# A masked attention kernel on one core: the ramp without piecewise sums, the projection in two PSUM banks, sixteen sign rows on VectorE

## The chip, the core and the metric

The kernel runs on one NeuronCore of a Trainium2 chip. Its engines are TensorE (PE, matrix products; PEld is its weight load), VectorE (DVE), ScalarE (ACT), GpSimd (POOL) and SyncE (SP, which issues most of the transfers). Each runs its own list of instructions in order; semaphores join them. The metric is the device time of one execution in microseconds.

## The reference

`x` is 4096 x 128 in float32, `adj` a 4096 x 4096 matrix of 0 and 1.

```python
h = jnp.maximum(_layernorm(x, axis=-1), 0.0)
Wh = h @ W
s1 = Wh @ a1
s2 = Wh @ a2
e = jax.nn.leaky_relu(s1[:, None] + s2[None, :], negative_slope=0.2)
att = jnp.where(adj > 0, e, -9e15)
att = jax.nn.softmax(att, axis=1)
x = x + jax.nn.elu(att @ Wh)
```

The leaky relu has two branches, and exp(s1+s2) and exp(0.2(s1+s2)) are both products of a factor of the row and a factor of the column. So the kernel needs no exponential per edge. It needs for each edge only the sign of s1+s2, and two sums of scaled rows of Wh: one over the edges of the one sign, one over those of the other.

## The kernel before, in words

**Units.** The 4096 nodes are 32 slots of 128. Four slots are a group; there are G = 8 groups. In the first part (the ramp, group g = 0 to 7) the rows of Wh are made. In the second part the rows of the result are made, eight groups w again, each of four tiles b of 128 output rows, each tile in two halves of 16 slots. A half is called by its number r = 0 to 7 in its group: it costs 32 matmuls, `sum_a` (L957) and `sum_b` (L961) in turn, into the banks PA[b % 2] and PB[b % 2].

**The ramp, for each group.** VectorE takes the moments (`row_moments`, L396, `row_stats`, L401 and L403), GpSimd the power -0.5 (`invert_std`, L347). Groups 0 to 2 are normalised by VectorE (L409), groups 3 to 7 by GpSimd (L354, L358). TensorE turns the group (`turn_h`, L929) into the bank TP, ScalarE stores it with the relu (`store_hT`, L796), TensorE projects it (`project`, L939) into the bank PJ: 130 columns, the last two being s1 and s2. VectorE copies these two (`read_s12`, L446). ScalarE makes the column's two factors (`factors`, L810), VectorE scales the rows by them (`scale_rows`, L452) into a ring of three buffers, ScalarE rounds them to float16 (`high`, L815), GpSimd subtracts for the low part (L365). Both parts are Y, the matmuls' moving operand. ScalarE also makes the signs (L801, one instruction for a slot and the 512 output rows of a group).

**Masks.** `code_edges` (L420) turns a half of a tile of `adj` into bytes V. `mask_b` (L428) takes the signs from it into BT, and `mask_a` (L432) leaves the rest in V. In the ramp the first four halves (tiles 0 and 1 of group 0) are masked and summed group by group as the rows become ready: `ramp_masks` (L439, L441) on VectorE and `ramp_sums` (L957, L961) on TensorE, two groups behind.

**Behind the ramp** come halves 4 to 7 of group 0 with some work of once: the turn of s1 and of the largest and smallest s2 (L995, L996), the choice of the path (L540 to L552), the mean of all rows (L1025, L695), the last eight sign rows of group 1 on VectorE (`last_signs`, L535). `add_sums` (L561) on VectorE reads a tile's two banks and counts `sums_read`; half r of tile b waits for that count before it writes the banks again (L1003). Then a loop runs over groups 1 to 6, and group 7 follows.

**What sets the order.** All five lists are written out by hand; nothing is planned or reordered. V and BT have four buffers, so `code_edges` of half r waits for the sums of half r - 4, and a tile of `adj` is loaded anew when its two halves are coded.

Of the kernel before, what the change touches and what calls it, by code (L numbers as in the profile page):

```python
# [6 lines left out]
def build(nc, x, adj, adjT, W, a1, a2, out):  # L7
# [8 lines left out]
    B = 4  # L16
# [16 lines left out]
    RAMP = 4  # L33
# [26 lines left out]
    DVE_SIGNS = 8  # L60

# [5 lines left out]
    with ctx:  # L67
# [152 lines left out]
        ramp_bt = sem("ramp_bt")  # L220
        ramp_at = sem("ramp_at")
# [114 lines left out]
        def _(pool):  # L336
# [13 lines left out]
            def normalise(w):  # L350
                h = h_sb[:, w % HR]
                if w >= HR:
                    pool.wait_ge(h_transposed, w - HR + 1)
                pool.tensor_tensor(h, x_sb[:, slots(w), :], mv[:, slots(w), 0:1].to_broadcast([P, B, D]),  # L354
                                   ALU.subtract).then_inc(centred, 1)
                pool.wait_ge(centred, w - FIRST_POOL + 1)
                pool.wait_ge(rstd_ready, w + 1)
                pool.tensor_tensor(h, h, per_slot(rstd[:, slots(w)], D), ALU.mult).then_inc(h_pool_ready, 1)  # L358

            for w in range(FIRST_POOL):  # L360
                invert_std(w)
            for g in range(G):

                pool.wait_ge(high_ready, g + 1)
                pool.tensor_tensor(y_half(g, 1), prod[:, g % RING], y_half(g, 0), ALU.subtract).then_inc(y_ready, 1)  # L365
                if g + FIRST_POOL < G:
                    invert_std(g + FIRST_POOL)
                    normalise(g + FIRST_POOL)
# [23 lines left out]
        def _(dve):  # L392
# [12 lines left out]
            def normalise(w):  # L405
                dve.wait_ge(rstd_ready, w + 1)
                for b in range(B):
                    s = w * B + b
                    dve.tensor_scalar(h_sb[:, w % HR, b, :], x_sb[:, s, :], mv[:, s, 0:1], rstd[:, s:s + 1],  # L409
                                      ALU.subtract, ALU.mult).then_inc(h_dve_ready, 1)  # L410

            def code_edges(w, r, early):
                b, hf = part(w, r)
                if early and r < RT:
# [3 lines left out]
                if not early:  # L418
                    dve.wait_ge(half_summed, w * GH + r - R + 1)
# [10 lines left out]
            def mask_a(w, r):  # L430
                dve.wait_ge(bt_ready, w * GH + r + 1 - RAMP)
# [3 lines left out]
            def ramp_masks(g):  # L435
                dve.wait_ge(v_ready, RT * (g // (G // H) + 1))
                dve.wait_ge(signs_ready, (g + 1) * B)
                signs = T32[:, 1, slots(g), 0:RT * P // B].rearrange("p s (b q) -> p b s q", b=RT)
                dve.tensor_tensor(ramp_words(BT, g), ramp_words(V, g), signs, ALU.bitwise_and).then_inc(ramp_bt, 1)  # L439
                dve.wait_ge(ramp_bt, g + 1)  # L440
                dve.tensor_tensor(ramp_words(V, g), ramp_words(V, g), ramp_words(BT, g),  # L441
                                  ALU.bitwise_xor).then_inc(ramp_at, 1)

            def read_s12(g):
                dve.wait_ge(wh_done, g + 1)
                dve.tensor_copy(s12[:, slots(g), :], projected[:, :, D:D + 2]).then_inc(s12_ready, 1)  # L446

            def scale_rows(g):
# [3 lines left out]
                dve.tensor_tensor(out[:, :, :, 0:D], projected[:, :, 0:D].unsqueeze(2).to_broadcast([P, B, 2, D]),  # L452
                                  out[:, :, :, D:C].to_broadcast([P, B, 2, D]), ALU.mult).then_inc(prod_ready, 1)

# [28 lines left out]
            dve.tensor_scalar(shift[:, 2:3], shift[:, 0:1], ALPHA, LOG_SCALE, ALU.mult, ALU.add).then_inc(shift_ready, 1)  # L483
            read_s12(0)
            row_moments(2)
            scale_rows(0)
            row_stats(2)
            code_edges(0, 0, True)
            normalise(2)

            for g in range(G):

                if g:
                    ramp_masks(g - 1)
                if g and g + FIRST_POOL < G:
                    row_moments(g + FIRST_POOL)
                if g == 1:
                    dve.wait_ge(row_done, 2)
                    dve.tensor_copy(s1row[:, GC:2 * GC], PR[:, :]).then_inc(row_stored[1], 1)
                if g + 1 < G:  # L500
                    read_s12(g + 1)
                    if g == 0:
                        row_moments(FIRST_POOL)
                    if g + FIRST_POOL < G:
                        row_stats(g + FIRST_POOL)
                    scale_rows(g + 1)
# [610 lines left out]
```

## Time and profile before

| | us |
|---|---|
| median of 3 runs (299.27 to 300.5) | 300.13 |
| the profiled execution | 299.52 |
| its span, first to last instruction | 297.8 |
| busy: PE, DVE, ACT, POOL | 260.3, 256.6, 191.6, 50.7 |
| mean granted TensorE clock | 0.95 of full |

The page of the profile gives busy shares by engine and by fortieth of the span, the chain of waits that ended last, and groups of instructions by line. A matmul's row gives its own duration, 0.27 us at full clock, while the next begins 0.11 us later; so the steps between starts are the cost, not the durations. The granted clock has two levels: 1.00 is 2.4 GHz and 0.50 is 1.2 GHz.

### The profile page before, as it was taken

How to read it: one execution, taken by the hardware profiler on the slowest of the kernel's cores; microseconds unless marked ns; L12 is line 12 of the kernel's file. 1: busy time of each engine (PE TensorE's matmuls, PEld its weight loads, DVE VectorE, ACT ScalarE, POOL GpSimd, SP SyncE). 2: the span in 40 equal slices, each digit the busy share in tenths (PEclk: the TensorE clock that was granted, in tenths of full speed). 3: DMA queues.
4: the chain of work that ended last, by engine and by line, in shares of the span. 5: the costliest groups of instructions: out<-in, count | busy, mean ns of one | idle time of the engine just before them, and what ended most of it. 6: DMA issues, size and time to landing. Idle time of an engine off the chain costs nothing.

```text
span 297.8 us, 6300 instructions
## 1 busy us (share of the span) xinstructions
PE 260.3 (87%) x2160; PEld 219.4 (74%) x2160; DVE 256.6 (86%) x501; ACT 191.6 (64%) x337; POOL 50.7 (17%) x44
## 2 busy tenths in 40 slices
PE   3738567759939999999999999999999999999991
PEld 1516345538837888888888888888888888888881
DVE  4889998698578998799789978997899799879983
ACT  3446559948988777777777877787778777201110
POOL 2169779532000001000100100010001000100000
PEclk9975968979986999999999999999999999999998
DMA  7997770025959788878887887779698878500000
GB/s 251 422 435 310 277 258 32 0 70 215 357 173 370 266 333 328 310 262 335 328 304 260 326 313 288 282 289 327 264 313 313 299 269 319 249 1 2 35 21 23
DMA packets 7524, 73.16 MB, mean 246 GB/s; under 512 B 902, under 2 KB 1556, under 8 KB 3028
## 3 DMA queue, kind: packets, MB, share of 16 engines
q1 hardware_dynamic: 6624, 69.47, 62.2%
q0 software_dynamic: 736, 3.42, 3.3%
q8 instruction: 9, 0.15, 0.2%
q10 hardware_dynamic: 148, 0.07, 0.1%
q14 instruction: 7, 0.06, 0.1%
HBM read 70.85 MB, written 2.11 MB: 245 GB/s over the span
## 4 chain that ended last, share of the span: by engine, by line
PE 74%; DVE 15%; ACT 4%; issue 3%; DMA 1%; POOL 1%; ACTq 1%; DVEq 0%
PE PA L957 37%; PE PB L961 37%; DVE V L441 3%; ACT T_mem L801 2%; DVE stats L396 2%; DVE BT L439 2%; DVE scratch L409 2%; DVE WhM L452 2%; DVE V L420 1%; DMA BT<-in_W 1%; POOL rstd L347 1%; ACT WhM L810 1%; DVE T_mem L535 1%; DVE WhM L561 0%; ACT Y L815 0%
## 5 line engine op out<-in xcount | busy, mean ns | idle before, releaser
L957 PE MATMUL PA<-Y,V 128*128 128x258 f16 x1024 | 234.5, 277 | 12.7 <-DVE V L441 8.0
L961 PE MATMUL PB<-Y,BT 128*128 128x258 f16 x1024 | 234.3, 278 | 0.0
L801 ACT ACTIVATE T_mem<-s1row,s (+1 forms) x248 | 156.0, 709 | 2.1 <-issue 1.3
L957 PEld LDWEIGHTS PA<-Y,V 128*128 128x128 fp8e4 x1024 | 102.1, 100 | 30.3 <-POOL Y L365 8.8
L961 PEld LDWEIGHTS PB<-Y,BT 128*128 128x128 fp8e4 x1024 | 100.7, 98 | 16.7
L420 DVE TENSOR_SCALAR V<-adj_sb 128x2048 uint8<-128x2048 int32 x64 | 79.7, 1246 | 16.1 <-PE PB L961 16.1
L841 ACT ACTIVATE WhM<-PB,E 128x258 f32<-128x258 f32 x32 | 15.2, 474 | 56.6 <-PE PB L961 56.6
L428 DVE TENSOR_TENSOR BT<-V,T_mem 128x512 int32<-128x512 int32 x60 | 41.0, 684 | 1.6 <-ACT T_mem L801 1.5
L383 POOL DMA_DIRECT2D out<-scratch x7 | 8.0, 1148 | 198.0 <-DVE scratch L595 198.0
L432 DVE TENSOR_TENSOR V<-V,BT 128x512 int32<-128x512 int32 x60 | 41.1, 684 | 0.2
L365 POOL TENSOR_TENSOR Y<-WhM,Y 128x1032 f16<-128x1032 f32 x8 | 17.6, 2201 | 4.0 <-ACT Y L815 4.0
L561 DVE SCALAR_TENSOR_TENSOR WhM<-PA,E,WhM 128x258 f32<-128x258 f32 x32 | 15.3, 479 | 2.5 <-PE PA L957 1.7
L939 PE MATMUL PJ<-Wext,T_mem 128*128 128x130 f32 x64 | 11.2, 328 | 7.2 <-ACT T_mem L796 7.1
L939 PEld LDWEIGHTS PJ<-Wext,T_mem 128*128 128x128 f32 x64 | 9.8, 230 | 9.6 <-ACT T_mem L796 9.5
L810 ACT ACTIVATE WhM<-s,shift 128x4 f32<-128x4 f32 x16 | 3.9, 293 | 17.6 <-DVE s L446 17.6
L929 PE MATMUL TP<-ident,scratch 128*128 128x128 f32 x32 | 6.9, 356 | 6.2 <-DVE scratch L409 4.3
L347 POOL TENSOR_TENSOR rstd<-veps,minushalf 128x4 f32<-128x4 f32 x8 | 9.0, 1127 | 16.6 <-DVE veps L403 16.4
L850 ACT ACTIVATE scratch<-scratch 128x128 f32<-128x128 f32 x4 | 1.2, 310 | 15.7 <-DVE scratch L617 15.7
L441 DVE TENSOR_TENSOR V<-V,BT 128x256 int32<-128x256 int32 x8 | 10.8, 1354 | 0.3
L929 PEld LDWEIGHTS TP<-ident,scratch 128*128 128x128 f32 x32 | 4.7, 179 | 8.7 <-DVE scratch L409 4.0
L452 DVE TENSOR_TENSOR WhM<-PJ,WhM 128x1024 f32<-128x1024 f32 x8 | 9.8, 1219 | 1.3 <-ACT WhM L810 1.1
L396 DVE BATCH_NORM_STATS2 stats<-x_sb 128x6 f32<-128x128 f32 x32 | 6.9, 274 | 3.4 <-DMA x_sb<-in_x 3.4
(89 smaller groups left out, 121.1 us busy)
## 6 DMA issues: line engine op xcount, KB each, us to landing
adj_sb<-in_adjT SPq DMA_DIRECT2D x30, 2048.0 KB, 7.7
adj_sb<-in_adjT SPq DMA_DIRECT2D x4, 1024.0 KB, 10.1
x_sb<-in_x SPq DMA_DIRECT2D x8, 256.0 KB, 4.1
out<-scratch POOLq DMA_DIRECT2D x7, 256.0 KB, 3.2
s1row<-s_rows POOLq DMA_DIRECT2D x1, 1536.0 KB, 7.6
out<-scratch SPq DMA_DIRECT2D x4, 64.0 KB, 2.6
BT<-in_W ACTq DMA_DIRECT2D x1, 64.0 KB, 3.2
BT<-in_a ACTq DMA_DIRECT2D x2, 0.5 KB
```

Source lines behind the costliest of these rows:

```text
L365: pool.tensor_tensor(y_half(g, 1), prod[:, g % RING], y_half(g, 0), ALU.subtract).then_inc(y_ready, 1)
L420: dve.tensor_scalar(V[:, r % R, :], adj_sb[:, b, hf * HC:(hf + 1) * HC], 0.0, float(EDGE), ALU.is_gt, ALU.mult).then_inc(v_ready, 1)
L428: dve.tensor_tensor(half_words(BT, r), half_words(V, r), signs, ALU.bitwise_and).then_inc(bt_ready, 1)
L432: dve.tensor_tensor(half_words(V, r), half_words(V, r), half_words(BT, r), ALU.bitwise_xor).then_inc(at_ready, 1)
L441: dve.tensor_tensor(ramp_words(V, g), ramp_words(V, g), ramp_words(BT, g), ALU.bitwise_xor).then_inc(ramp_at, 1)
L452: dve.tensor_tensor(out[:, :, :, 0:D], projected[:, :, 0:D].unsqueeze(2).to_broadcast([P, B, 2, D]), out[:, :, :, D:C].to_broadcast([P, B, ...
L561: dve.scalar_tensor_tensor(both[:, b, :], PA[b % 2][:, 0:2 * C], E[:, 0, bass.ds(w * B + b, 1)], partB[:, b, :], ALU.mult, ALU.add).then_i ...
L801: act.activation(T8[:, (w + 1) % 2, s, :], s1row[:, bass.ds(w * GC, GC)], ACT.Sign, bias=s12[:, s, 1:2]).then_inc(signs_ready, count)
L841: act.activation(partB[:, b, :], PB[b % 2][:, 0:2 * C], ACT.Copy, scale=E[:, 1, bass.ds(w * B + b, 1)]).then_inc(partB_ready, 1)
L939: t = nc.tensor.matmul(projected[:, b, :], hT[:, w * B + b, :], Wext[:, :], start=True, stop=True)
L957: return nc.tensor.matmul(PA[b % 2][:, 0:2 * C], fp8_slot(V, r, s % HS), Y[:, s, 0, :], start=s == 0, stop=s == S - 1)
L961: return nc.tensor.matmul(PB[b % 2][:, 0:2 * C], fp8_slot(BT, r, s % HS), Y[:, s, 1, :], start=s == 0, stop=s == S - 1)
```

## The change

- `ramp_masks` and `ramp_sums` are gone. The first four halves are coded, masked and summed whole, as the others, in the order (0,0), (1,0), (0,1), (1,1); their coding and masks stand in VectorE's list at g = 3 to 6 and behind the last scaling, their sums in TensorE's list behind the last projection.
- VectorE normalises all groups, group g + 3 behind the scaling of group g; the moments are taken four groups ahead. GpSimd keeps the power and the subtraction.
- The projection goes to two banks in turn, PJ0 and PJ1, 128 columns wide; the columns of s1 and s2 are a matmul of their own, 2 columns wide, into the bank PR. Projecting group w waits for the scaling of group w - 2, no longer w - 1. s1 spread over the partitions goes to PA[0] and PA[1].
- ScalarE makes three signs a group in the ramp, VectorE the last eight of group 0 behind the last scaling, and the last eight of group 1 in one piece.
- The turns of L995 and L996 now stand behind half 3, the smaller matmuls of once behind halves 5 and 6. VectorE adds the sums of tiles 0 and 1 behind the masks of half 5.

The core of the diff:

```diff
-            def ramp_masks(g):
-                dve.wait_ge(v_ready, RT * (g // (G // H) + 1))
...
             for g in range(G):
-                if g:
-                    ramp_masks(g - 1)
...
+                if g + AHEAD < G:
+                    row_moments(g + AHEAD)
+                    row_stats(g + AHEAD)
+                if g + 1 < G:
+                    read_s12(g + 1)
+                scale_rows(g)
+                if g + 3 < G:
+                    normalise(g + 3)
...
+                if g == 3:
+                    code_edges(0, 0)
+                if g == 4:
+                    code_edges(0, 1)
+                if g == 5:
+                    masks(0, 0)
+                if g == 6:
+                    code_edges(0, 2)
+                    masks(0, 1)
...
+            last_signs(0, ACT_SIGNS, S)
+            code_edges(0, 3)
...
+            masks(0, 2)
+            masks(0, 3)
...
             dve.sem_inc(sums_read, 1)
+            dve.wait_ge(turned, 1)
...
+            code_edges(0, 4)
+            masks(0, 4)
...
+            code_edges(0, 5)
+            masks(0, 5)
             dve.wait_ge(e_ready, 1)
             add_sums(0, 0)
             add_sums(0, 1)
...
             def project(w):
...
+                if w >= 2:
+                    pe.wait_ge(prod_ready, w - 1)
...
+                    nc.tensor.matmul(projected[w % 2][:, b, :], rows, Wext[:, 0:D], start=True, stop=True)
+                    t = nc.tensor.matmul(p_s12[:, b, :], rows, Wext[:, D:D + 2], start=True, stop=True)
...
+            turn_h(1)
             project(0)
             spread_s1(0)
-            for g in range(G):
+            for g in range(1, G):
                 if g + 1 < G:
                     turn_h(g + 1)
...
+                project(g)
```

TensorE's list at the third and fourth projection, before (PJ is the projection's bank, TP that of the turns, scratch the normalised rows, T_mem the turned ones):

```order
L939 MATMUL PJ<-Wext,T_mem 128x130 x4
L929 MATMUL TP<-ident,scratch 128x128 x4
L957 MATMUL PA<-Y,V 128x258
L961 MATMUL PB<-Y,BT 128x258
L957 MATMUL PA<-Y,V 128x258
```

and now:

```order
L910 MATMUL TP<-ident,scratch 128x128 [waits hT_ready,h_ready]
L910 MATMUL TP<-ident,scratch 128x128 x3
L922 MATMUL PJ<-Wext,T_mem 128x128 [waits prod_ready,s12_ready,wext_ready,hT_ready]
L923 MATMUL PR<-Wext,T_mem 128x2
L922 MATMUL PJ<-Wext,T_mem 128x128
L923 MATMUL PR<-Wext,T_mem 128x2
L922 MATMUL PJ<-Wext,T_mem 128x128
L923 MATMUL PR<-Wext,T_mem 128x2
```

The sums between turn and projection are gone, and each projection has eight matmuls instead of four.

VectorE's list from the masks of half 5 on, before (V and BT are the masks, the rows with WhM<-PA are `add_sums`):

```order
L428 TENSOR_TENSOR BT<-V,T_mem 128x512 [waits signs_ready,v_ready]
L432 TENSOR_TENSOR V<-V,BT 128x512 [waits bt_ready]
L561 SCALAR_TENSOR_TENSOR WhM<-PA,E,WhM 128x258 [waits partB_ready,e_ready]
L561 SCALAR_TENSOR_TENSOR WhM<-PA,E,WhM 128x258 [waits partB_ready]
L670 COPY s1T<-PR 24x128 [waits turned]
L671 TENSOR_REDUCE mmT<-PR 2x1
```

and now, from the wait for the turns on:

```order
L650 COPY s1T<-PR 24x128 [waits turned]
L651 TENSOR_REDUCE mmT<-PR 2x1
L653 TENSOR_SCALAR mmD<-ident,mmT 2x2 [waits mm_step]
L655 TENSOR_REDUCE hsum<-hsum 128x1 [waits hT_ready]
L403 TENSOR_SCALAR V<-adj_sb 128x2048 [waits half_summed,adj_loaded2]
L411 TENSOR_TENSOR BT<-V,T_mem 128x512 [waits signs_ready,v_ready]
L415 TENSOR_TENSOR V<-V,BT 128x512 [waits bt_ready]
L659 TENSOR_SCALAR hsumrep<-ones,hsum 128x128 [waits hsum_step]
L403 TENSOR_SCALAR V<-adj_sb 128x2048 [waits half_summed,adj_loaded2]
L411 TENSOR_TENSOR BT<-V,T_mem 128x512 [waits signs_ready,v_ready]
L415 TENSOR_TENSOR V<-V,BT 128x512 [waits bt_ready]
L544 SCALAR_TENSOR_TENSOR WhM<-PA,E,WhM 128x258 [waits partB_ready,e_ready]
```

The first `add_sums` stood ahead of the wait for the turns and now stands behind it and behind the coding and masks of halves 4 and 5.

## Rows read from the trace of the kernel before

**Rows 1.** The page: busy time and clock in 40 slices.
```profile
PE 260.3 (87%) x2160; PEld 219.4 (74%) x2160; DVE 256.6 (86%) x501; ACT 191.6 (64%) x337; POOL 50.7 (17%) x44
...
PEclk9975968979986999999999999999999999999998
```

**Rows 2.** By stretch: busy PE, PEld, DVE, ACT, POOL; clock, DMA share, GB/s.
```profile
19.50:25.70 6.20, 3.70 (x15) 3.00 (x16) 6.10 (x16) 4.46 (x9) 4.72 (x4) 0.50 0.99 425
26.10:29.10 3.00, 3.00 (x16) 2.11 (x14) 2.93 (x10) 2.18 (x5) 2.89 (x3) 0.50 0.51 218
29.10:36.00 6.90, 4.09 (x32) 2.98 (x29) 6.77 (x16) 3.41 (x9) 5.12 (x4) 1.00 0.65 223
...
58.40:63.00 4.60, 0.00 (x1) 0.03 (x1) 4.50 (x8) 4.32 (x8) 2.48 (x2) 1.00 0.00 0
63.00:66.40 3.40, 3.40 (x17) 2.27 (x18) 3.33 (x8) 0.00 (x0) 0.00 (x0) 0.53 0.44 92
...
88.80:93.90 5.10, 5.09 (x24) 3.58 (x25) 5.10 (x8) 5.10 (x10) 0.00 (x0) 0.50 0.85 334
94.00:290.00 196.00, 196.00 (x1756) 170.59 (x1755) 175.79 (x307) 127.28 (x217) 8.04 (x7) 1.00 0.70 258
```

**Rows 3.** Order of time on TensorE: start us, us, engine, line.
```profile
19.54 1.11 PE L929 MATMUL TP<-ident,scratch 128*128 128x128 f32 x4 [3.19 <-DVE scratch L409]
22.54 2.10 PE L939 MATMUL PJ<-Wext,T_mem 128*128 128x130 f32 x8 [1.89 <-ACT T_mem L796]
...
29.87 1.16 PE L939 MATMUL PJ<-Wext,T_mem 128*128 128x130 f32 x8 [0.36 <-ACT T_mem L796]
...
46.91 0.60 PE L929 MATMUL TP<-ident,scratch 128*128 128x128 f32 x4
...
68.75 0.27 PE L957 MATMUL PA<-Y,V 128*128 128x258 f16 x1 [0.16 <-issue]
68.86 0.27 PE L961 MATMUL PB<-Y,BT 128*128 128x258 f16 x1
...
79.58 0.38 PE L1022 MATMUL PR<-mmD,ones 2*128 2x2 f32 x2
...
88.81 0.38 PE L957 MATMUL PA<-Y,V 128*128 128x258 f16 x1 [4.48 <-DVE WhM L561]
```

**Rows 4.** Order of time on VectorE.
```profile
10.35 1.11 DVE L409 TENSOR_SCALAR scratch<-x_sb,mv,rstd 128x128 f32<-128x128 f32 x4 [1.13 <-POOL rstd L347]
...
16.63 2.86 DVE L409 TENSOR_SCALAR scratch<-x_sb,mv,rstd 128x128 f32<-128x128 f32 x4 [0.90 <-POOL rstd L347]
...
57.37 1.22 DVE L452 TENSOR_TENSOR WhM<-PJ,WhM 128x1024 f32<-128x1024 f32 x1 [0.56 <-ACT WhM L810]
...
69.96 1.21 DVE L420 TENSOR_SCALAR V<-adj_sb 128x2048 uint8<-128x2048 int32 x1
...
72.54 1.67 DVE L535 TENSOR_SCALAR T_mem<-s1row,minus_s 128x512 int8<-128x512 f32 x4
...
74.19 1.22 DVE L420 TENSOR_SCALAR V<-adj_sb 128x2048 uint8<-128x2048 int32 x1
...
83.86 0.28 DVE L695 COPY meanS<-PR 128x128 f32<-128x128 f32 x1
```

**Rows 5.** Order of time on GpSimd.
```profile
16.56 2.07 POOL L365 TENSOR_TENSOR Y<-WhM,Y 128x1032 f16<-128x1032 f32 x1
```

**Rows 6.** Order of time on ScalarE.
```profile
50.48 1.06 ACT L815 ACTIVATE Y<-WhM 128x1032 f16<-128x1032 f32 x1
...
52.49 0.49 ACT L810 ACTIVATE WhM<-s,shift 128x4 f32<-128x4 f32 x2 [0.34 <-DVE s L446]
...
55.29 1.06 ACT L815 ACTIVATE Y<-WhM 128x1032 f16<-128x1032 f32 x1
...
60.03 2.54 ACT L801 ACTIVATE T_mem<-s1row,s 128x512 int8<-128x512 f32 x4
```

**Rows 7.** Transfers: issues by line, KB each, median us to landing.
```profile
adj_sb<-in_adjT SPq DMA_DIRECT2D x30, 2048.0 KB, 7.7
```

More of the change, by code:

```diff
@@ L348, in invert_std @@
                                    ALU.pow).then_inc(rstd_ready, 1)
[L350 to L360, printed above, removed]
+            for w in range(AHEAD):
                 invert_std(w)
             for g in range(G):
+                if g + AHEAD < G:
+                    invert_std(g + AHEAD)
                 pool.wait_ge(high_ready, g + 1)
                 pool.tensor_tensor(y_half(g, 1), prod[:, g % RING], y_half(g, 0), ALU.subtract).then_inc(y_ready, 1)
-                if g + FIRST_POOL < G:
-                    invert_std(g + FIRST_POOL)
-                    normalise(g + FIRST_POOL)
             pool.wait_ge(s1T_ready, 1)
@@ L417, in code_edges @@
                     dve.wait_ge(adj_loaded[b], w * 16 + 16)
-                if not early:
+                if not (isinstance(w, int) and w == 0 and r < R):
                     dve.wait_ge(half_summed, w * GH + r - R + 1)
@@ L451, in scale_rows, with last_signs, masks @@
                 out = prod[:, g % RING]
-                dve.tensor_tensor(out[:, :, :, 0:D], projected[:, :, 0:D].unsqueeze(2).to_broadcast([P, B, 2, D]),
+                dve.tensor_tensor(out[:, :, :, 0:D], projected[g % 2].unsqueeze(2).to_broadcast([P, B, 2, D]),
                                   out[:, :, :, D:C].to_broadcast([P, B, 2, D]), ALU.mult).then_inc(prod_ready, 1)
+            def last_signs(w, first, last):
+                for s in range(first, last):
+                    dve.tensor_scalar(T8[:, (w + 1) % 2, s, :], s1row[:, w * GC:(w + 1) * GC],
+                                      minus_s2[:, s - ACT_SIGNS:s - ACT_SIGNS + 1], float(EDGE), ALU.is_lt,
+                                      ALU.mult).then_inc(dve_signs, 1)
+            def masks(w, r):
+                mask_b(w, r)
+                mask_a(w, r)
             row_moments(0)
@@ L668, in _ @@
             add_sums(0, 1)
[L669 to L678 removed]
+            code_edges(0, 6)
+            masks(0, 6)
             dve.wait_ge(wh_done, G)
@@ L864, in group @@
                     scale_sums(w, b)
+            act.wait_ge(wh_done, G)
+            act.wait_ge(row_done, ROWS)
+            act.wait_ge(row_stored[1], 1)
+            signs(1, 0, 12)
             act.wait_ge(e_ready, 1)
@@ L949, in spread_s1 @@
                     pe.wait_ge(wa_step, 2)
-                else:
-                    pe.wait_ge(row_stored[w - 1], 1)
-                nc.tensor.matmul(PR[:, :], warep[:, 0, :], columns(w * GC, (w + 1) * GC), start=True,
+                nc.tensor.matmul(p_row[w][:, :], warep[:, 0, :], columns(w * GC, (w + 1) * GC), start=True,
                                  stop=True).then_inc(row_done, 1)
@@ L1006, in group @@
             def group(w, first, last):
-                for r in range(RAMP if first else 0, GH):
+                for r in range(GH):
                     b, hf = part(w, r)
@@ L1018, in group @@
                     t.then_inc(half_summed, 1)
-                    if first and r == RAMP + 2:
+                    if first and r == R - 1:
+                        pe.wait_ge(mm_step, 2)
+                        pe.wait_ge(s12_ready, G)
+                        nc.tensor.transpose(PR[0:S - ROWS * B, P:2 * P], s12[:, ROWS * B:S, 0], ident[:, :])
+                        nc.tensor.transpose(PR[0:2, 0:P], mm[:, :], ident[:, :]).then_inc(turned, 1)
+                    if first and r == R + 1:
                         pe.wait_ge(s1T_ready, 1)
@@ L1022, in group @@
                         nc.tensor.matmul(PR[:, 0:2], ones[0:2, :], mmD[:, :], start=True, stop=True).then_inc(mm_spread, 1)
+                    if first and r == R + 2:
                         pe.wait_ge(hsum_step, 2)
```

195 lines of the change are left out of this document (66 added, 129 removed).

## The prediction

> **What bounds the kernel now.** I read the page's busy shares and clock line first [rows 1], then the busy times by stretch [rows 2], and then the order of time on TensorE, VectorE and GpSimd before the loop [rows 3 to 5]. The kernel has three stages. In the loop, from 88.81 us to the end, TensorE is never idle: in 196 us it is busy for 196.00 at full clock [rows 2]. What counts there is the time at which the loop starts. The end of the last scaling of rows (57.37 + 1.22 = 58.6, L452 [rows 4]) closes the ramp. Between it and 88.81 lie the halves 4 to 7 of the first group, 68.75 to 84, and a wait of 4.5 us, after which TensorE has to work at half clock for 5.1 us [rows 2, 3]. So I follow one number: when does TensorE start half (1,0) of the loop. I call it T. Before, T = 88.81; from T to the end of the span 297.8 - 88.81 = 209.0 us; and the profiled execution took 299.52, 1.72 more than its span (the median of the runs shown, 300.13, is 0.6 above it).
>
> **What moves.** The sums of the first four halves no longer run piecewise in the ramp, 16 matmuls a group, where most of them lay in time that was free anyway. They come after it as whole halves: 32 matmuls, 3.58 us at full clock (steps of 0.11, 68.75 to 68.86 [rows 3]) and 6.9 at half clock (24 matmuls in 5.1 us at clock 0.50, so 0.215 each [rows 2]). The work put behind the ramp is the first cost; the second is what VectorE has to do, in its order, between these halves. I walk it in four stretches.
>
> **Stretch 1, the ramp.** After the change one round has a closed chain. Scaling of group g-1 ends; VectorE normalises group g+2 (4 instructions in 1.11 us, L409 at 10.35 [rows 4]); TensorE turns it (0.60 at full clock, 1.11 at half [rows 3]); only behind that, in its order, stands the projection of g+1; the small copy of s1 and s2 (0.1) follows, and then the scaling of group g (1.22). Before, the third link was GpSimd's, three groups ahead. The projection had 8 passes in 1.16 us at full clock and 2.10 at half [rows 3]; now 8 passes of 2 columns are added, each with its own weight load. No row shows that mixture. The nearest is L1022, two passes of 2 columns in 0.38 us of which the last one's duration is 0.27, so 0.11 a pass [rows 3]. Bounds: nothing if they hide under the wide ones, and the price of wide ones (1.16, or 2.10 at half clock) above. I take 0.9 at full clock by that row, and 1.3 at half clock, between 0.9 and 2.10. Projection: 2.06 or 3.4. The round: 1.11 + 0.60 + 2.06 + 0.1 + 1.22 = 5.1 us at full clock, 1.11 + 1.11 + 3.4 + 0.1 + 1.22 = 6.9 at half clock. ScalarE needs less: from rounding to rounding it took 4.81 us before (50.48 to 55.29), 0.34 of it a wait; with three signs instead of four, at 0.61 each (60.03: four in 2.54, the last 0.70), that is 3.86 [rows 6].
>
> Which clock? In the ramp before, 19.5 to 25.7 ran at 0.50 with TensorE busy 3.70 of 6.20 us, and 29.1 to 36 at 1.00 with 4.09 of 6.90 [rows 2]: at about 60% busy it kept whichever it had, and it was the piecewise sums (26.1 to 29.1) that raised it. Now the sums are gone, and TensorE works 2.66 of 5.1 us (52%), in one piece with a hole of over 2 us. I take 6.2 a round, nearer the half clock, and keep 5.1 and 6.9 as ends.
>
> The first scaling: normalise(1) ends at 11.46; the turn 1.11 and projection 3.4 at half clock bring 16.0; the copy 0.15, normalise(2) 1.11, turn 0.60, projection 2.06, copy 0.1 and scaling 1.22 bring 21.2. Five rounds carry the chain to the scaling of group 5. Group 6 has no normalising before it, but a projection between 2.06 and 3.4, then copy and scaling: 3.4 to 4.8, I take 4.3 (its two masks, 0.68 each, lie beside: 69.96 to 72.54 is a coding of 1.22 and two of them [rows 4]). Between the scalings 6 and 7 VectorE has an edge coding 1.22, two masks 1.37, four small ones 0.75, the scaling 1.22, and in it falls one subtraction of GpSimd. Beside such a one VectorE stood still: L409 took 2.86 instead of 1.11 while L365 ran from 16.56 to 18.63 [rows 4, 5]. So 2.1 more: 6.65. S7, the end of the last scaling, = 21.2 + 5 x 6.2 + 4.3 + 6.65 = 63.15 (57.65 and 66.65 at the ends); before 58.6.
>
> **Stretch 2, to half 4.** Behind S7 VectorE does eight signs (2 x 1.67 = 3.3 [rows 4]), an edge coding 1.22, two small reductions 0.3, two masks 1.37, and the last subtraction of GpSimd, 2.1, falls into the signs. With 0.1 to TensorE, half 2 starts at S7 + 8.4. L535 did not run beside GpSimd before, so its 2.1 is bounded by 0 and 2.25; I take the value of the nearest row, L409, also a TENSOR_SCALAR of floats. The Trainium skill (SBUF — State Buffer, "Who interferes with whom") says that a tensor_scalar in a two-port mode and a GpSimd instruction shut each other out for a whole instruction; by that rule 2.1 stays, and if it did not hold for the signs half 2 would start at S7 + 6.3. The trace's 2.86 beside 1.11 is that rule at work.
>
> Halves 2 and 3 then take 7.2 us. Half 1 is over some 5 us earlier (its masks are done 2 us before S7), and after 4.6 idle us (58.4 to 63) the clock was 0.53 for 3.4 us [rows 2]: half the speed, 1.7 lost. Then comes the wait that I hold for the main cost. Half 4 writes the banks of half 0 and 2, so TensorE waits for sums_read, which add_sums(0,0) gives. In VectorE's new order that stands behind the wait for the two turns at the end of half 3, four small instructions, and the complete edge coding and masks of halves 4 and 5. From the end of half 3: turns 0.4, small ones 0.75, 2.58 for coding with masks (69.96 to 72.54 [rows 4]), 0.2, again 2.58, add_sums 0.48, 0.33 to TensorE: 7.3 us idle. Before, add_sums stood ahead of all this and half 4 started 0.33 us after its end. So half 4 starts at S7 + 8.4 + 7.2 + 1.7 + 7.3 = S7 + 24.6; before S7 + 10.15.
>
> **Stretch 3, to T.** After 7.3 idle us the clock is low again, 1.7 lost. Three halves 10.8, the two small matmuls 0.4 and 0.6, then the mean is copied (L695): 13.5 us after half 4 starts. From L695's start to T before it was 88.81 - 83.86 = 4.95 (the flag, the branch, a mask, a coding, a mask, add_sums [rows 3, 4]); that is untouched. T = half 4 + 18.45 (before 20.06). VectorE's second eight signs, 3.3, and the codings lie beside the halves 4 to 6: it needs 2.8 + 3.3 + 2.6 = 8.7 us there, the halves last 10.8. Half 7 ends 1.2 us before T instead of 4.5.
>
> **Stretch 4, the loop.** No instruction of it changes. Before it began with 5.1 us at clock 0.50 [rows 2], 2.55 us lost. With TensorE idle for 1.2 us only I expect full clock: 209.0 - 2.55 = 206.45.
>
> **Sum.** T = 63.15 + 24.6 + 18.45 = 106.2. Span 106.2 + 206.45 = 312.65, and with 1.72 outside it 314.4 us, 14.9 above the profiled execution of before. Of it 4.6 comes from the ramp, 14.4 from the stretch to half 4, and 1.6 + 2.55 are given back.
>
> **The rivals.**
> - *TensorE keeps the full clock in the ramp*: 5.1 a round, S7 = 57.65, 308.9 us, and 307.2 if half 2 starts warm too. For it: 29.1 to 36 stayed at 1.00 at 59% busy. Against: the holes are longer now.
> - *The ramp runs wholly at half clock*: 6.9 a round, S7 = 66.65, 317.9 us. For it: 19.5 to 25.7 stayed at 0.50 although 60% busy, and nothing like the run of sums at 26.1 is left in the ramp to raise it. The Trainium skill (TensorE: Matmul & The Clock Gate, "Part 4: PE-mode transpose") says that transposes do not count as busy for the clock; by that the ramp would be at this end. The trace can't tell: its transposes never run alone for long.
> - *Not slower: ScalarE's pace sets the ramp.* If TensorE's turn and projection were hidden, each round would cost 3.86, S7 = 51.45, and T = 94.5: 302.7 us. To get to 299.5 the round must be 3.2 us, or 3.6 with the signs free of GpSimd's lock. It decides from a round below 3.6. Against: the order normalise, turn, projection, scaling is fixed by waits, and its four durations alone make 5.0.
> - *The loop gets slower as well*, because the loads of its first tiles are issued later against T (for the fourth tile of group 1 the coding that frees it ended at 75.41, 13.4 before T [rows 4]; now at half 4 + 7.3, 11.1 before T): a load lands in 7.7 us [rows 7], so it holds; if it doesn't, 2 to 4 us more, 317 to 320.
>
> **How the numbers follow.** Forecast (mixed clock, 311 to 317) 0.43; full clock in the ramp 0.25; half clock 0.22; slower loop 0.06; not slower 0.04. The range leaves out what is below 305.5 (full clock, warm half 2 and free signs together would give 305.1) and above 320.5 (half clock with 2.55 instead of 1.7 lost at halves 2 and 4 gives 319.6). A change under 0.5% can't be told from none here; below it I put 0.02 each for same and faster, and 0.96 for slower.
>
> **What would show it.** In the profile after: projections of 16 passes in 2 to 3.4 us, and scalings 5 to 7 us apart, the last ending between 57 and 67; a clock near 0.5 in most of the ramp; TensorE idle for about 7 us before half 4, released by VectorE's add_sums; T near 106; the loop with 206.5 us behind T at full clock. It is wrong if the last scaling ends before 52, if half 4 follows half 3 within 3 us, or if the loop starts with a stretch at half clock.

## The result, and the profile after

| | before | after |
|---|---|---|
| median of the runs taken side by side, us | 299.81 (4 runs) | 315.74 (4 runs: 313.51, 313.66, 317.82, 317.97) |
| the profiled execution | 299.52 | 313.51 |
| its span | 297.8 | 311.9 |
| mean granted clock | 0.95 | 0.931 |

The ratio is 1.053, its 95% interval 1.0425 to 1.0635. The forecast was 314.4 us, with a range from 305.5 to 320.5. Of two kernels further down, single runs were over 1.5% longer than the kernel's shortest: the ratios leave these runs out, the medians have them in.

The page after, the lines that answer to [rows 1]:

```profile
PE 271.7 (87%) x2224; PEld 233.6 (75%) x2224; DVE 254.9 (82%) x521; ACT 186.8 (60%) x329; POOL 39.7 (13%) x34
...
PEclk9999555697969999999999999999999999999998
```

One slice is 7.8 us. From the fifth on the clock is 0.5 for three slices in a row and 0.6 in the next; before, one slice alone stood at 0.5 [rows 1]. TensorE has more busy time, not less: the same matmuls, more of them at half clock, and 64 more passes of two columns.

By stretch, in the columns of [rows 2]:

```profile
19.00:29.00 10.00, 6.14 (x47) 5.23 (x46) 8.69 (x32) 7.05 (x14) 5.62 (x5) 1.00 0.91 388
...
33.00:56.00 23.00, 16.28 (x76) 16.05 (x77) 11.98 (x30) 14.09 (x30) 10.97 (x5) 0.50 0.00 0
...
71.30:80.00 8.70, 8.65 (x66) 7.00 (x66) 1.20 (x2) 2.60 (x6) 0.00 (x0) 0.84 0.51 213
80.00:86.80 6.80, 0.15 (x2) 0.00 (x0) 6.44 (x13) 5.34 (x9) 2.86 (x2) 0.81 0.17 58
86.80:100.50 13.70, 13.65 (x103) 11.07 (x104) 10.57 (x22) 4.28 (x8) 0.00 (x0) 0.84 1.01 387
105.40:290.00 184.60, 184.51 (x1651) 160.62 (x1652) 167.31 (x280) 128.02 (x215) 8.32 (x6) 1.00 0.76 281
```

33 to 56 us ran wholly at 0.50 although TensorE was 71% busy. In 80 to 86.8 TensorE did nothing while VectorE was busy. The last row is the loop, full and at full clock as before.

VectorE after, in order of time: the scalings (L426), a mask (L411, L415), the signs (L432), the first small copy behind the turns (L650), the sums of tiles 0 and 1 (L544) and the mean (L678). It answers to [rows 4]:

```profile
20.98 1.22 DVE L426 TENSOR_TENSOR WhM<-PJ,WhM 128x1024 f32<-128x1024 f32 x1
...
25.73 1.22 DVE L426 TENSOR_TENSOR WhM<-PJ,WhM 128x1024 f32<-128x1024 f32 x1
...
31.01 1.22 DVE L426 TENSOR_TENSOR WhM<-PJ,WhM 128x1024 f32<-128x1024 f32 x1
...
37.74 1.22 DVE L426 TENSOR_TENSOR WhM<-PJ,WhM 128x1024 f32<-128x1024 f32 x1
...
51.12 0.17 DVE L420 COPY s<-PR 128x8 f32<-128x8 f32 x1 [3.28 <-PE PR L923]
51.21 1.22 DVE L426 TENSOR_TENSOR WhM<-PJ,WhM 128x1024 f32<-128x1024 f32 x1
...
56.35 1.22 DVE L426 TENSOR_TENSOR WhM<-PJ,WhM 128x1024 f32<-128x1024 f32 x1
...
58.61 0.68 DVE L411 TENSOR_TENSOR BT<-V,T_mem 128x512 int32<-128x512 int32 x1
59.33 2.45 DVE L415 TENSOR_TENSOR V<-V,BT 128x512 int32<-128x512 int32 x1
...
62.35 1.22 DVE L426 TENSOR_TENSOR WhM<-PJ,WhM 128x1024 f32<-128x1024 f32 x1
63.48 5.07 DVE L432 TENSOR_SCALAR T_mem<-s1row,minus_s 128x512 int8<-128x512 f32 x8
...
80.19 0.28 DVE L650 COPY s1T<-PR 24x128 f32<-24x128 f32 x1 [7.66 <-PE PR L987]
...
86.27 0.87 DVE L544 SCALAR_TENSOR_TENSOR WhM<-PA,E,WhM 128x258 f32<-128x258 f32 x2
...
89.65 3.25 DVE L432 TENSOR_SCALAR T_mem<-s1row,minus_s 128x512 int8<-128x512 f32 x8
...
100.51 0.29 DVE L678 COPY meanS<-PR 128x128 f32<-128x128 f32 x1 [2.86 <-PE PR L995]
```

The rounds are 4.75, 5.28 and then three of 6.73 or 6.74 us (37.74 to 51.21 holds two of them). The clock was 1.00 from 19 to 29 us and fell between 29 and 31, inside the second of them. In the long ones VectorE stands still for 3.28 us until TensorE's projection ends. Behind the ramp it stands still for 7.66 us until the turns behind half 3 are there. Only after that does it do what TensorE waits for.

TensorE after, the starts that answer to [rows 3]; the bracket is the idle time before and its releaser:

```profile
71.35 0.38 PE L938 MATMUL PA<-Y,V 128*128 128x258 f16 x1 [5.69 <-DVE V L415]
79.77 0.27 PE L986 MATMUL PR<-ident,s 128*24 128x128 f32 x1
...
86.85 0.37 PE L938 MATMUL PA<-Y,V 128*128 128x258 f16 x1 [6.70 <-DVE WhM L544]
...
105.49 0.27 PE L938 MATMUL PA<-Y,V 128*128 128x258 f16 x1 [1.52 <-DVE WhM L544]
```

These are half 2, the turns behind half 3, half 4, and the loop's first half, T. VectorE and TensorE wait for each other in turn here: one is idle from 72.5 to 80.2, the other from 80.2 to 86.85. From T to the end of the span it is 311.9 - 105.49 = 206.4 us.

### The profile page after: what moved, and what is told of

Its sections match the earlier page's. It is cut to its first block, busy times and chain, and to the rows that moved or that the text cites. A ratio compares the mean times of both kernels' runs of the same rounds, so it can differ in the third digit from the quotient of the medians.

```text
span 311.9 us, 6424 instructions
## 1 busy us (share of the span) xinstructions
PE 271.7 (87%) x2224; PEld 233.6 (75%) x2224; DVE 254.9 (82%) x521; ACT 186.8 (60%) x329; POOL 39.7 (13%) x34
## 4 chain that ended last, share of the span: by engine, by line
PE 80%; DVE 12%; issue 2%; ACT 2%; DMA 1%; POOL 1%; ACTq 0%; DVEq 0%
PE PA L938 35%; PE PB L942 35%; PE PJ L922 5%; DVE WhM L426 3%; DVE scratch L392 2%; PE TP L910 2%; PE PR L923 2%; ACT T_mem L784 2%; DVE V L403 2%; DVE V L415 1%; DMA x_sb<-in_x 1%; DVE BT L411 1%; POOL rstd L339 1%; PE PA L933 1%; DVE stats L377 1%
## 5 line engine op out<-in xcount | busy, mean ns | idle before, releaser
L784 ACT ACTIVATE T_mem<-s1row,s (+1 forms) x240 | 151.0, 709 | 0.8 <-issue 0.2
L415 DVE TENSOR_TENSOR V<-V,BT 128x512 int32<-128x512 int32 x64 | 45.6, 713 | 0.3
L411 DVE TENSOR_TENSOR BT<-V,T_mem 128x512 int32<-128x512 int32 x64 | 43.8, 685 | 2.5 <-ACT T_mem L784 1.5
L922 PE MATMUL PJ<-Wext,T_mem 128*128 128x128 f32 x64 | 20.7, 423 | 1.6 <-DVE WhM L426 1.6
L798 ACT ACTIVATE Y<-WhM 128x1032 f16<-128x1032 f32 x8 | 8.6, 1076 | 17.6 <-DVE WhM L426 17.6
L544 DVE SCALAR_TENSOR_TENSOR WhM<-PA,E,WhM 128x258 f32<-128x258 f32 x32 | 15.3, 480 | 1.7 <-PE PA L938 1.7
L922 PEld LDWEIGHTS PJ<-Wext,T_mem 128*128 128x128 f32 x64 | 15.1, 290 | 1.6 <-issue 1.6
L923 PEld LDWEIGHTS PR<-Wext,T_mem 128*128 128x128 f32 x64 | 15.2, 291 | 0.0
L420 DVE COPY s<-PR 128x8 f32<-128x8 f32 x8 | 1.3, 167 | 15.7 <-PE PR L923 15.7
L923 PE MATMUL PR<-Wext,T_mem 128*128 128x2 f32 x64 | 12.3, 262 | 0.0
L834 ACT ACTIVATE scratch<-scratch 128x128 f32<-128x128 f32 x4 | 1.2, 310 | 15.7 <-DVE scratch L600 15.7
L392 DVE TENSOR_SCALAR scratch<-x_sb,mv,rstd 128x128 f32<-128x128 f32 x32 | 8.9, 340 | 1.4 <-POOL rstd L339 1.4
```

Of the source, the lines that this page charges most:

```text
L411: dve.tensor_tensor(half_words(BT, r), half_words(V, r), signs, ALU.bitwise_and).then_inc(bt_ready, 1)
L415: dve.tensor_tensor(half_words(V, r), half_words(V, r), half_words(BT, r), ALU.bitwise_xor).then_inc(at_ready, 1)
L544: dve.scalar_tensor_tensor(both[:, b, :], PA[b % 2][:, 0:2 * C], E[:, 0, bass.ds(w * B + b, 1)], partB[:, b, :], ALU.mult, ALU.add).then_i ...
L784: act.activation(T8[:, (w + 1) % 2, s, :], s1row[:, bass.ds(w * GC, GC)], ACT.Sign, bias=s12[:, s, 1:2]).then_inc(signs_ready, count)
L922: nc.tensor.matmul(projected[w % 2][:, b, :], rows, Wext[:, 0:D], start=True, stop=True)
L923: t = nc.tensor.matmul(p_s12[:, b, :], rows, Wext[:, D:D + 2], start=True, stop=True)
```

## The experiments

Seven of the kernels start from the changed kernel and alter one thing or several, one is the changed kernel itself once more, one starts from the kernel before, and one from the best of the others. All times are medians; all ratios are to the kernel before on the same chip.

### The sums of tiles 0 and 1 ahead of the wait for the turns

```diff
             dve.sem_inc(sums_read, 1)
+            code_edges(0, 4)
+            masks(0, 4)
+            code_edges(0, 5)
+            masks(0, 5)
+            dve.wait_ge(e_ready, 1)
+            add_sums(0, 0)
+            add_sums(0, 1)
             dve.wait_ge(turned, 1)
```

(and these seven lines taken out further down)

> The changed kernel with one piece of VectorE's list moved: the coding and masks of halves 4 and 5 and the two add_sums stand ahead of the wait for the turns behind half 3. Theory (TensorE's wait before half 4 is only VectorE's order, since add_sums(0,0) gives the banks back behind that wait): TensorE goes from half 3 to half 4 with under 1 us idle instead of 6.7, half 4 starts near 80.1 instead of 86.85 and stays at full clock, the loop starts near 97 instead of 105.4; about 305 us, 8.4 less than 313.5. Rival (another wait, the codings or ScalarE's scaling, ends just behind it): half 4 stays within 2 us of 86.85 and the time above 311.

Measured: 306.99 us, ratio 1.0239 (1.0196 to 1.0282), span 305.0. TensorE in that kernel:

```profile
71.20 0.37 PE L938 MATMUL PA<-Y,V 128*128 128x258 f16 x1 [5.69 <-DVE V L415]
...
80.70 0.27 PE L986 MATMUL PR<-ident,s 128*24 128x128 f32 x1
80.81 0.27 PE L987 MATMUL PR<-ident,mm 128*2 128x128 f32 x1
...
98.52 0.27 PE L938 MATMUL PA<-Y,V 128*128 128x258 f16 x1 [1.64 <-DVE WhM L544]
```

Behind the turns no row of TensorE has an idle time until the mean's matmul: half 4 follows at once, and the 6.70 us wait is gone. T is 98.5, 7.0 earlier; I had put it at 97. The missing 1.5 lies mostly in halves 2 and 3 (71.20 to 80.70 is 9.5 us against 8.4), which happened to run longer at half clock. So the 6.70 us of waiting were VectorE's order and nothing else.

### The projection ahead of the turn

```diff
             for g in range(1, G):
+                project(g)
+                if g < ROWS:
+                    spread_s1(g)
                 if g + 1 < G:
                     turn_h(g + 1)
-                project(g)
-                if g < ROWS:
-                    spread_s1(g)
```

> The changed kernel with TensorE's two steps of a ramp round exchanged: the projection of a group stands ahead of the turn of the next one. Theory (the round is a closed chain through normalising, turn, projection and scaling): normalising and turn leave the chain, the three rounds of 6.73 us fall to about 4.9 (projection 3.35 at half clock, copy, scaling), the last scaling ends near 58 instead of 63.6, about 308 us. Rival (VectorE's and GpSimd's own work, 4.8 to 5.3 a round, and the clock set the rounds and the order does not matter): the last scaling stays above 62 and the time above 312.

Measured: 310.49 us, ratio 1.0340 (1.0303 to 1.0377). The last scaling ended at 60.6 instead of 63.6, not at 58. The long rounds fell from 6.73 to 5.31 us, not to 4.9. And the first one grew, from 4.75 to 6.57 us (21.25 to 27.82): its scaling waits for ScalarE's factors.

```profile
27.82 1.23 DVE L426 TENSOR_TENSOR WhM<-PJ,WhM 128x1024 f32<-128x1024 f32 x1 [0.99 <-ACT WhM L793]
```

These 1.8 us are a good part of the 2.6 by which the last scaling came later than forecast. TensorE in one of the long rounds, this kernel:

```profile
42.50 1.09 PE L910 MATMUL TP<-ident,scratch 128*128 128x128 f32 x4
44.38 0.80 PE L922 MATMUL PJ<-Wext,T_mem 128*128 128x128 f32 x2 [0.78 <-ACT T_mem L779]
...
47.52 0.43 PE L923 MATMUL PR<-Wext,T_mem 128*128 128x2 f32 x2
47.81 1.09 PE L910 MATMUL TP<-ident,scratch 128*128 128x128 f32 x4
```

The chain of the theory is open: VectorE's normalising is no longer in it. In its place TensorE has a round of its own. A projection now needs the turn that ran just before it, stored by ScalarE: 3.43 of projection, 1.09 of turn and 0.78 of waiting for the store, 5.3 in all. The theory was right in what the edit takes away and overlooked what it puts there. The clock stayed at 0.50 from 33 to 53 us with TensorE 84% busy (16.88 of 20.0 us):

```profile
33.00:53.00 20.00, 16.88 (x76) 15.70 (x77) 13.52 (x34) 15.13 (x33) 9.43 (x6) 0.50 0.01 1
```

### The eight signs of group 0 back on ScalarE

```diff
-                signs(0, g * 3, g * 3 + 1)
+                signs(0, g * 4, g * 4 + 1)
                 high(g)
-                signs(0, g * 3 + 1, g * 3 + 2)
-                signs(0, g * 3 + 2, g * 3 + 3, 1 if g + 1 < G else 1 + DVE_SIGNS)
+                signs(0, g * 4 + 1, g * 4 + 4)
...
-            last_signs(0, ACT_SIGNS, S)
             code_edges(0, 3)
```

> The changed kernel with the eight sign rows of group 0 given back to ScalarE (four a ramp round instead of three), those of group 1 left on VectorE. Theory (they stand alone between the last scaling and half 2, while ScalarE has 2.7 us idle in each round): half 2 starts 2.9 us earlier, at 68.4 instead of 71.35, the last subtraction of GpSimd now holding up the mask behind the coding; about 310.6 us. Rival (ScalarE's extra sign lengthens each round, or the lock costs as much as the signs did): half 2 within 1 us of 71.35, time above 312.5.

Measured: 310.66 us, ratio 1.0346 (1.0310 to 1.0382). Half 2 starts at 68.09 instead of 71.35, and the ramp's rounds are the same (6.73; the last scaling ends at 63.4). That is 3.3 us for signs that take 3.25 alone. So the eight signs lay wholly on the path, and ScalarE had room for them.

### The ramp's holes filled

```diff
                 project(g)
                 if g < ROWS:
                     spread_s1(g)
+                if g + 2 < G:
+                    for _ in range(8):
+                        nc.tensor.matmul(PB[0][:, 0:P], ident[:, :], ones[:, :], start=True, stop=True)
```

> The changed kernel with 8 extra products of two constant 128 x 128 matrices (16 passes of 0.11 us) behind each of the projections 1 to 5, into a bank that nobody reads then; they compute nothing of the result and only fill TensorE's hole of 2.4 us in the round. Theory (what the ramp loses beyond 5.1 us a round is the clock, lost because the piecewise sums are gone): the granted clock in the ramp stays near 1.00, the rounds of 6.73 fall to about 5.1, the last scaling ends near 57.5, about 307 us. Rival (the clock is not what makes the rounds long, or fillers do not hold it): clock near 0.5 from 30 to 56, rounds of 6.7 or more, 313 us or above since the fillers then take 3.5 us each.

Measured: 308.69 us, ratio 1.0285 (1.0251 to 1.0319). VectorE's scalings and TensorE's clock in that kernel:

```profile
30.85 1.22 DVE L426 TENSOR_TENSOR WhM<-PJ,WhM 128x1024 f32<-128x1024 f32 x1
...
35.60 1.22 DVE L426 TENSOR_TENSOR WhM<-PJ,WhM 128x1024 f32<-128x1024 f32 x1
...
40.35 1.22 DVE L426 TENSOR_TENSOR WhM<-PJ,WhM 128x1024 f32<-128x1024 f32 x1
```

The stretch of the ramp by the columns of [rows 2], the same kernel:

```profile
33.00:41.00 8.00, 7.34 (x64) 7.15 (x65) 6.51 (x21) 6.80 (x16) 6.00 (x3) 1.00 0.00 0
...
33.00:56.00 23.00, 19.94 (x144) 17.87 (x145) 17.75 (x39) 17.21 (x36) 13.46 (x6) 0.85 0.12 36
```

The first round is 4.86 us and the next four are 4.75 or 4.76, a little under the 5.1 forecast for full clock. The clock is 1.00 as long as there are fillers; the last of them ends at 42.1 us, and what lowers the mean to 0.85 lies behind it. Only the fillers were added, work that nothing waits for, and each of the three long rounds became 2 us shorter. This is the clock's share of the ramp, by experiment. The last scaling ends at 57.3, 6.3 earlier than in the changed kernel; the span fell by 4.3 only. The other 2.0 was given back behind the ramp: from half 2 to the turns it is 9.8 us instead of 8.4, from half 4 to the copy of the mean 14.4 instead of 13.7, both at low clock for longer (a mean of 0.71 instead of 0.84, and 0.80 instead of 0.84).

### The waits behind the ramp filled

```diff
+                    if first and r == 1:
+                        pe.wait_ge(hT_ready, G)
+                        for _ in range(16):
+                            nc.tensor.matmul(TP[:, 0:P], ident[:, :], ones[:, :], start=True, stop=True)
                     if first and r == R - 1:
...
                         nc.tensor.transpose(PR[0:2, 0:P], mm[:, :], ident[:, :]).then_inc(turned, 1)
+                        for _ in range(28):
+                            nc.tensor.matmul(TP[:, 0:P], ident[:, :], ones[:, :], start=True, stop=True)
```

> The changed kernel with fillers (products of constants that compute nothing of the result) in TensorE's two long waits behind the ramp: 16 between half 1 and half 2, 28 behind the turns after half 3. Nothing else is moved, and the waits stay as long. Theory (each wait costs 1.7 to 2.5 us beyond itself, since the clock is low behind it): halves 2 and 3 take 7.3 us instead of 8.4 to 9.8, half 4 to the copy of the mean 12 instead of 13.7 to 14.4, about 311 us or 3.3 less than the changed kernel's median of 314.4, with less spread. Rival (the low clock behind the waits is paid by time that is free anyway, because VectorE is late too): less than 1 us.

Measured: 311.27 us, ratio 1.0343 (1.0312 to 1.0375), span 308.2. By stretch, in the columns of [rows 2]:

```profile
71.30:80.00 8.70, 8.70 (x80) 7.76 (x79) 2.25 (x7) 3.87 (x8) 0.74 (x1) 1.00 0.53 217
80.00:87.00 7.00, 6.56 (x59) 6.19 (x59) 6.83 (x11) 3.84 (x7) 2.10 (x2) 1.00 0.43 141
87.00:99.50 12.50, 12.50 (x113) 10.76 (x111) 9.91 (x23) 4.97 (x9) 0.00 (x0) 1.00 0.99 383
```

The waits are as long as before and the clock is 1.00 behind each. Half 2 to the turns takes 7.15 us (71.11 to 78.26) instead of 8.42, half 4 to the mean 11.64 (85.33 to 96.97) instead of 13.66: 3.3 us together in the profiles. By the ratios, 1.0467 for the changed kernel in its second series below and 1.0343 here, it is 3.7 us. Against my expectation the spread did not get less: two of its six runs took 315.9 and 316.7 us.

### The changed kernel once more

> The changed kernel again, for the spread of its times (313.5, 313.7, 317.8 and 318.0 us) and a second profile. Theory (the spread is the ramp's clock: the longer times have all rounds at half clock and a last scaling near 67 to 68, the shorter ones two or three rounds at full clock and one near 63.6): times in the same two places, and a profile near 316 us of span shows rounds of 6.7 us from the second on. Rival (the spread comes from the loop or the loads): a longer profile has the same ramp and its extra time behind the loop's start.

Measured: 314.35 us (313.64 to 315.8, 5 runs), ratio 1.0467 (1.0444 to 1.0490). The profiled run has a span of 314.1, 2.2 more than the first. Its ramp is the same, with the last scaling at 62.24 + 1.22; the extra time is in the halves behind it:

```profile
71.25 0.38 PE L938 MATMUL PA<-Y,V 128*128 128x258 f16 x1 [5.69 <-DVE V L415]
81.04 0.27 PE L986 MATMUL PR<-ident,s 128*24 128x128 f32 x1
...
88.12 0.37 PE L938 MATMUL PA<-Y,V 128*128 128x258 f16 x1 [6.70 <-DVE WhM L544]
```

Half 2 to the turns 9.8 us instead of 8.4, half 4 to the mean 14.4 instead of 13.7. So for this profile my theory, the ramp's clock, is wrong, and the clock behind the two waits explains 2.0 of 2.2 us. The runs of 318 us did not come again.

### The three edits together

> The changed kernel with the three edits that were run alone taken together: add_sums ahead of the wait for the turns, the projection ahead of the turn, the eight signs of group 0 on ScalarE. Theory (each shortens its own piece of one chain, so the gains of the profiled spans, 6.9, 2.4 and 2.8 us, add up): span near 299.8, about 301.5 us. Rival (they share a piece, or the earlier start of halves 2 and 3 only lengthens a later wait): above 304 us.

Measured: 300.41 us (10 runs, 297.83 to 302.11), ratio 1.0002 (0.9973 to 1.0031): no difference from the kernel before. The gains add up. Beside the changed kernel's 314.35, the medians of the single edits are 7.4, 3.9 and 3.7 us less, 15.0 together; the three at once bring 13.9. By the profiled spans it is 12.1 together and 15.7 at once. The ten runs lie 4.3 us apart, so neither difference means anything.

### The three edits, filled

```diff
+                if g + 2 < G:
+                    for _ in range(6):
+                        nc.tensor.matmul(PB[0][:, 0:P], ident[:, :], ones[:, :], start=True, stop=True)
...
+                    if first and r == 1:
+                        pe.wait_ge(hT_ready, G)
+                        for _ in range(10):
+                            nc.tensor.matmul(TP[:, 0:P], ident[:, :], ones[:, :], start=True, stop=True)
```

> The three edits together, with fillers (products of constants that compute nothing of the result): 6 behind each turn of the ramp's rounds 1 to 5 and 10 between half 1 and half 2. Theory (at full clock the rounds fall to VectorE's 4.75, the last scaling ends near 57, and halves 2 and 3 lose less to the clock): 297 to 299.5 us, at least as fast as before. Rival (the fillers only delay the projections, or the time is bound by VectorE behind the last scaling): 300 us or more.

Measured: 296.30 us, ratio 0.9855 (0.9822 to 0.9887), 1.1 to 1.8% faster than the kernel before. The first round of its ramp takes 7.09 us, the next four 4.57 or 4.58. VectorE's scalings in this kernel, now released by ScalarE, and the stretch of these rounds by the columns of [rows 2]:

```profile
42.21 1.23 DVE L426 TENSOR_TENSOR WhM<-PJ,WhM 128x1024 f32<-128x1024 f32 x1 [0.98 <-ACT WhM L791]
...
46.79 1.23 DVE L426 TENSOR_TENSOR WhM<-PJ,WhM 128x1024 f32<-128x1024 f32 x1 [0.97 <-ACT WhM L791]
```

```profile
33.00:47.00 14.00, 10.64 (x91) 9.91 (x89) 11.92 (x34) 13.67 (x29) 9.39 (x5) 1.00 0.00 1
```

This is the pace that the rival "not slower" of the prediction had in mind (3.86 with three signs a round, 0.61 more with four). It is reached only after the chain is opened and the clock held.

### The spread of s1 behind the turn

```diff
                 project(g)
-                if g < ROWS:
-                    spread_s1(g)
                 if g + 1 < G:
                     turn_h(g + 1)
+                if g < ROWS:
+                    spread_s1(g)
```

> The three edits with fillers, and the spreading of s1 over the partitions for group 1 put behind the turn of group 2 instead of ahead of it. Theory (the first round took 7.1 us instead of 4.6 because this product of 512 columns stands between projection and turn, and ScalarE's factors stand behind the turn's store): the second scaling ends about 1 us earlier and the time falls by up to 1 us, to 295.3. Rival (VectorE's copy of that spread row and the lock make up for it): within 0.5 us of 296.3.

Measured: 295.16 us (292.14 to 297.07), ratio 0.9799 (0.9764 to 0.9833). The first round fell from 7.09 to 4.91 us (24.57 - 19.66). This is the best version that was run, 2.0% below the kernel before (1.7 to 2.4). Its own profile was a short run (292.14), so its span of 290.5 overstates the gain over the former version. Between the medians it is 1.1 us, and the ranges overlap: the shorter first round is shown, its worth in time is not.

### The kernel before, filled ahead of the loop

```diff
             group(0, True, False)
+            pe.wait_ge(hT_ready, G)
+            for _ in range(16):
+                nc.tensor.matmul(TP[:, 0:P], ident[:, :], ones[:, :], start=True, stop=True)
             pe.wait_ge(flag_ready, 1)
```

> The kernel before with 16 products of two constant matrices (32 passes, about 3.6 us at full clock) behind half 7 of group 0, into a bank that nobody reads then; they compute nothing of the result and fill the 4.5 us in which TensorE waits for half (1,0). Theory (the loop of before began with 5.1 us at half clock because of this wait, 2.55 us lost, as stretch 4 of the prediction has it): the loop starts at the same time at full clock, 2.5 us less, about 297.3 us. Rival (what the start of the loop loses at low clock is made up later, since VectorE or the loads hold the first halves up anyway): within 0.7 us of before.

Measured: 297.92 us (297.77 to 299.0), ratio 0.9944 (0.9925 to 0.9963), so 2.0 us between the medians, 1.7 by the ratio, of 2.5 expected. By stretch, this kernel, in the columns of [rows 2]:

```profile
84.00:89.70 5.70, 4.83 (x44) 4.51 (x41) 4.20 (x9) 4.37 (x8) 0.00 (x0) 1.00 0.29 88
89.70:94.00 4.30, 4.26 (x39) 3.75 (x40) 4.30 (x7) 4.30 (x8) 0.00 (x0) 1.00 0.86 324
```

The loop's start:

```profile
89.73 0.27 PE L957 MATMUL PA<-Y,V 128*128 128x258 f16 x1 [0.91 <-DVE WhM L561]
```

The stretch behind it is at 1.00, where it was at 0.50 [rows 2]. From there to the end of the span it is 296.0 - 89.73 = 206.3 us instead of 209.0, so 2.7 less. The loop starts 0.9 us later than before, against the expectation. The fillers are not the reason: the copy of the mean, ahead of them, already starts 0.9 us later (84.79 instead of 83.86) in this run, whose clock behind the ramp was lower (a mean of 0.94 instead of 0.98 from 66 to 84 us). So the fillers gave back 2.7 us, and 0.9 of it was lost earlier. Stretch 4 of the prediction took 2.55 us as given back; the experiment shows the cause in the kernel before itself.

## Why the prediction was right, and where its terms were off

It named one number, T, and four stretches. Between the two profiles the ramp grew by 5.0 us (58.6 to 63.6), the way from there to half 4 by 13.1 (10.15 to 23.3); half 4 to T gave back 1.4 and the loop 2.6. The forecast had 4.6, 14.4, 1.6 and 2.55. Beside the first profile of the changed kernel:

| | forecast | measured |
|---|---|---|
| end of the first scaling | 21.2 | 22.2 |
| five rounds, mean | 6.2 | 6.05 |
| group 5 to group 6 | 4.3 | 5.1 |
| group 6 to group 7 | 6.65 | 6.0 |
| S7, end of the last scaling | 63.15 | 63.6 |
| S7 to half 2 | 8.4 | 7.8 |
| half 2 to the turns | 8.9 | 8.4 |
| turns to half 4 | 7.3 | 7.1 |
| half 4 to T | 18.45 | 18.6 |
| T | 106.2 | 105.5 |
| T to the end of the span | 206.45 | 206.4 |

The mechanisms were right; that T came within 0.7 us is in part luck. The first scaling and group 5 to group 6 took 1.8 us more than forecast, the rounds, group 6 to group 7 and the way to half 4 together 2.7 less.

- **The ramp's chain was the right mechanism.** The edit that opens it takes a long round from 6.73 to 5.31; the fillers, with the chain closed, take it to 4.75. The price of the projection was good: at half clock four tiles took 3.4 us from the first start to the next matmul (52.68 to 56.09; forecast 3.4), at full clock 1.8 (23.77 to 25.61; forecast 2.06).
- **The mean of the rounds came from two kinds.** 6.2 was a mixture of 5.1 and 6.9; the trace has 4.75 and 5.28, then 6.73 three times. The clock was 1.00 over the first and most of the second, and 0.50 from 33 to 56 us. The step that failed here is the choice of one mean between the two prices: the ramp changed its clock once and kept the low one. The first rounds have the same turns as the later ones, and where the projections made most of a busy share of 84% the clock stayed at 0.50 as well; the turns alone therefore don't decide it. Nor does the busy share: with the three edits and fillers the clock stayed at 1.00 at 76% (10.64 of 14.0 us), below those 84%. The runs do not settle what holds it. The Trainium skill (TensorE: Matmul & The Clock Gate, "Part 4: PE-mode transpose") says that transposes do not count as busy in the same way. The 0.50 behind 31 us agrees with that; the first round, at 1.00 with the same turns, is not explained by it.
- **The first scaling was forecast 1.0 us too early.** The step that failed: normalise(2), then the turn, all at full clock. TensorE's order has the spread of s1 for group 0 (512 columns) between the projection and this turn, and I had left it out. VectorE's normalising ended at 17.3, the turn began at 17.78: 0.5 us. The other half is the clock: the turn took 1.06 us, the price at half clock, and the first tiles of the projection behind it were at that price too.

```profile
15.94 2.06 PE L933 MATMUL PA<-T_mem,warep 128*128 128x512 f32 x2
17.78 1.06 PE L910 MATMUL TP<-ident,scratch 128*128 128x128 f32 x4
```

- **Group 5 to 6 was 0.8 too short.** I took a middle between 3.4 and 4.8. The projection ran at half clock and began only 0.25 us after the scaling (51.21 + 1.22 to 52.68): 5.1, above my upper end, since I had counted no time between the links.
- **The lock cost less than a full subtraction, twice.** Eight signs took 5.07 us beside GpSimd and 3.25 alone, so 1.8 for a forecast of 2.1. Between scalings 6 and 7 a mask took 2.45 instead of 0.69 beside a subtraction, again 1.8. No row before had the signs beside GpSimd; now one has. The Trainium skill's rule that the prediction weighed ("SBUF — State Buffer", "Who interferes with whom"), that one of the two blocks the other for a whole instruction, agrees with the signs: 1.8 of the 2.08 us that GpSimd's subtraction takes alone.
- **The wait before half 4 was what I held it for**: 6.70 us of idle, 7.1 with the turns, against 7.3. Taking it away brought T 7.0 us earlier.
- **The low clock behind the waits** was forecast at 1.7 us twice. Filling the waits gave 1.3 and 2.0 in the profiles, 3.7 together by the ratios.
- **The loop** starts at full clock behind a wait of 1.52 us, and the rival of later loads is not seen: it takes 206.4 us.

The median is 1.3 us above the forecast, since two of four runs took near 318 us. Their mean granted clock is 0.910, that of the two near 313.6 us 0.931. From these means I estimate 57 us at half clock against 43 (0.09 x 2 x 316.2 and 0.069 x 2 x 311.9), 14 us more in runs that are 4.3 us longer. Where these 14 us lie is open, as no profile fell on such a run. The second profile of the same kernel shows 2 us from the clock behind the waits. The clock is not all of the spread either: with the three edits together one run took 297.91 us at a mean clock of 0.946 and another 302.11 at 0.950. What makes that difference is open.

## What to carry to other kernels

Taking work out of an engine's idle time can make the rest slower. Here the piecewise sums seemed to stand in the way of the ramp, but without anything in their place TensorE's clock stayed low; a few products of constants there were worth 2 us in each of three rounds, and a third of that was lost again behind the ramp. When a list is written out by hand, look for the instruction that gives a buffer back, and put it ahead of every wait that its receiver has to end: one misplaced pair of additions cost 7 us of 315. And when a chain is opened by exchanging two steps, write down at once which new pair stands back to back.

## What the runs showed of the hardware

- TensorE's busy share does not tell its clock. It stayed at 0.50 for 20 us while it was 84% busy with float32 projections and turns (5.31 us a round). With fillers it stayed at 1.00 for 14 us while it was 76% busy (4.58 us a round), and for 8 us at 92% (4.75 us a round).
- VectorE's eight sign rows took 5.07 us beside one GpSimd subtraction and 3.25 alone, and GpSimd's subtraction took up to 2.90 us instead of 2.08 beside VectorE's coding (40.15 us, the coding from 39.90): in these rows whoever came second waited.
- A two-column float32 matmul with its own weight load cost as much as one of 130 columns. From start to start, a tile of 130 columns took 0.22 us at full clock and 0.43 at half (kernel before, two passes each). A tile of 128 with the two columns apart took 0.445 (24.13 to 24.58) and 0.855 (34.92 to 35.77 in the changed kernel).
